# First stage of a two-stage convolution kernel: the load of X in six gated batches, and TensorE's sums of X moved behind the first round

**Profile.** One profiled execution on the slowest core, in us unless ns is written; L12 is line 12 of the kernel. 1 busy time (PEld: TensorE's weight loads), 2 busy tenths in 40 slices (PEclk: granted clock), 3 DMA queues, 4 the chain that ended last, 5 costly groups with the idle time before them and its releaser, 6 DMA issues.

```text
span 12943.2 us, 485526 instructions
## 1 busy us (share of the span) xinstructions
PE 11032.0 (85%) x210378; PEld 4936.7 (38%) x210378; DVE 10815.0 (84%) x8174; ACT 9995.6 (77%) x6534; POOL 704.4 (5%) x1160
## 2 busy tenths in 40 slices
PE   6777758888888888888888888888888888888888
PEld 2333323334344433334333433343433334433433
DVE  3444439999999999998999988899998999999998
ACT  4555548888888888888888887888888888888887
POOL 3333320000000000000000000000000000000000
PEclk8888879999999999999999999999999999999999
DMA  6566635655555555555555555555555555555654
GB/s 158 164 167 169 169 101 122 132 123 114 126 132 127 119 120 129 130 122 114 129 131 123 122 120 131 116 122 127 132 125 114 124 132 127 122 118 128 132 126 99
DMA packets 796528, 1662.84 MB, mean 128 GB/s; under 512 B 178225, under 2 KB 178578, under 8 KB 745458
## 3 DMA queue, kind: packets, MB, share of 16 engines
q1 hardware_dynamic: 737394, 1499.36, 52.7%
q0 software_dynamic: 57344, 134.33, 2.9%
HBM read 961.66 MB, written 671.10 MB: 126 GB/s over the span
## 4 chain that ended last, share of the span: by engine, by line
PE 57%; DVE 13%; issue 10%; SPq 3%; ACT 2%; DMA 1%; DVEq 0%; ACTq 0%
PE acc L1190 30%; PE acc L1269 11%; PE ln L1190 6%; PE ln L1225 4%; DVE prod L1105 3%; PE ln L1215 3%; DVE ud L1064 2%; PE ln L1228 2%; DVE fo L1041 2%; DVE uz L1064 2%; DVE yd L1089 2%; DVE yd L1081 2%; DMA yd<-ysc 1%; PE acc L1279 1%; ACT anchor L823 1%
## 5 line engine op out<-in xcount | busy, mean ns | idle before, releaser
L1105 DVE SCALAR_TENSOR_TENSOR prod<-ratio,prod 128x2048 f32<-128x2048 f32 x2048 | 4684.1, 2287 | 217.1 <-PE acc L1190 69.3
L1105 DVE SCALAR_TENSOR_TENSOR prod<-ratio,anchor 128x2048 f32<-128x2048 f32 x1024 | 2341.8, 2287 | 217.1 <-PE acc L1190 117.4
L1190 PE MATMUL acc<-prod,cst 32*32 32x512 f32 x49152 | 2416.0, 648 | 44.4 <-issue 35.8
L823 ACT ACTIVATE anchor<-anchor 128x2048 f32<-128x2048 f32 x1024 | 1943.1, 1898 | 0.1
L434 PE MATMUL pc<-X,gband 32*32 32x512 f32 x24320 | 1235.9, 724 | 251.6 <-DVE Y L359 136.2
L359 DVE SCALAR_TENSOR_TENSOR Y<-smap,nrm,pc 128x512 f32<-128x512 f32 (+1 forms) x768 | 529.8, 742 | 970.0 <-PE pc L434 969.4
L1190 PE MATMUL acc<-anchor,cst 32*32 32x512 f32 x16384 | 857.9, 681 | 485.1 <-DVE yd L1089 238.9
L1190 PEld LDWEIGHTS acc<-prod,cst 32*32 32x32 f32 x49152 | 913.9, 107 | 847.1 <-issue 666.9
L1190 PE MATMUL acc<-prod,wa 32*32 32x512 f32 x24576 | 1007.2, 599 | 0.0
L1215 PE MATMUL ln<-sq,s 128*32 128x256 f32 (+1 forms) x9216 | 704.6, 417 | 341.2 <-ACT sq L840 149.8
L1190 PE MATMUL acc<-prod,wd 32*32 32x512 f32 x24576 | 980.1, 598 | 0.4 <-issue 0.4
(11 more groups left out here) (177 smaller groups left out, 17735.9 us busy)
## 6 DMA issues: line engine op xcount, KB each, us to landing
xt<-y SPq DMA_DIRECT2D x512, 256.0 KB, 4.4
ysc<-y SPq DMA_DIRECT2D x1024, 128.0 KB, 2.9
yd<-ysc SPq DMA_DIRECT2D x256, 512.0 KB, 5.7
ya<-ysc SPq DMA_DIRECT2D x512, 256.0 KB, 5.8
asc<-ya SPq DMA_DIRECT2D x512, 256.0 KB, 3.9
dsc<-yd SPq DMA_DIRECT2D x256, 512.0 KB, 4.4
yd<-dsc SPq DMA_DIRECT2D x1024, 128.0 KB, 4.5
z<-asc SPq DMA_DIRECT2D x1024, 128.0 KB, 7.5
```

Source lines behind the costliest of these rows:

```text
L823: A(anchor[i][:, :], anchor[i][:, :], ACT.Exp, scale=-1.0).then_inc(anchor_ready, 1)
L1105: STT(out=prod[slot][:, :], in0=ratio[name][:, :], scalar=RATIO_MAX, in1=src[:, :], op0=ALU.min, op1=ALU.mult).then_inc(prod_ready, 1)
L1190: ins = MM(dst[32 * j:32 * j + 32, q, :], weights[32 * q:32 * q + 32, :], src[32 * q:32 * q + 32, 512 * j:512 * j + 512], start=start, sto ...
```

**Old kernel.**

- time, median of 2 runs: 12917.08 us (12905.98 to 12928.18)
- profiled execution, its own time: 12944.9 us
- span of the profiled execution: 12943.2 us
- granted TensorE clock, mean: 0.949
- busy over the span: PE 85%, PEld 38%, DVE 84%, ACT 77%, POOL 5%
- one pass of ScalarE over X (L221, L224): 4505 ns, 4503 ns
- one squaring of Y on ScalarE (L229), its read: 1912 ns, 187 ns
- one eviction on VectorE (L359): 742 ns
- one start of a store on GpSimd (L207): 597 ns
- one group of stage 1: starts and bytes of the X load: 8 starts, 2 x (60 + 576 + 512 + 20) KB

**Computes.**

```python
def _L0_conv_ref(X, kernel, stride, padding):
    ...
    Xf = X.reshape(B * C, 1, H, W)
    out = lax.conv_general_dilated(Xf, kernel[None, None, :, :], window_strides=(stride, stride), padding=[(padding, padding), (padding, padding)], dimension_numbers=('NCHW', 'OIHW', 'NCHW'))
    ...
def _gn(v, G=16, eps=1e-5):
    B_, C_, H_, W_ = v.shape
    g = v.reshape(B_, G, C_ // G, H_, W_)
    m = jnp.mean(g, axis=(2, 3, 4), keepdims=True)
    s = jnp.var(g, axis=(2, 3, 4), keepdims=True)
    return ((g - m) / jnp.sqrt(s + eps)).reshape(v.shape)
...
x = x + _L0_conv_ref(_gn(x), L0_conv_kernel, 1, 2)
x = x + _L1_conv_ref(_gn(x), ...)
```

**Change tried.** The four loads of each channel become a load of the two edge pieces and six of up to three blocks each, so a group takes 16 starts in place of 8. After the start (edge pieces and the first batch) SyncE waits, for groups from the fifth on, until VectorE has evicted units 1, 4, 5, 8 and 9 of the group that is being convolved before it starts the next two or three pieces. TensorE's `sums1` of the next group, with its wait for ScalarE's squares, moves from ahead of the first round to behind it.

```diff
--- before.py
+++ after.py
@@ -134,7 +134,7 @@
         gn2_stored = sem("gn2_stored")
 
         block = c1.enter_context(nc.Block())
-        LOADS = 8
+        LOADS = 16
         FULL = NBI - 1 - NS
 
         def stores():
@@ -167,18 +167,49 @@
 
             sp.wait_ge(cleared, NX)
 
+            def edge_rows(k, n, s):
+                p0, img, done = 64 * s, xg[n, s], x_loaded[k]
+                sp.dma_start(X[k][p0 + 2:p0 + 32, 0, 2:W + 2], img[0:BR + 2, :]).then_inc(done, 16)
+                sp.dma_start(X[k][p0 + 32:p0 + 34 + LAST, FULL, 2:W + 2], img[H - LAST - 2:H, :]).then_inc(done, 16)
+
+            def upper_rows(k, n, s, a, b):
+                p0, img = 64 * s, xg[n, s]
+                src = bass.AP(tensor=img.tensor, offset=img.offset + (BR * a - 2) * W, ap=[[W, 32], [BR * W, b - a], [1, W]])
+                sp.dma_start(X[k][p0:p0 + 32, a:b, 2:W + 2], src).then_inc(x_loaded[k], 16)
+
+            def lower_rows(k, n, s, a, b):
+                p0, img = 64 * s, xg[n, s]
+                src = bass.AP(tensor=img.tensor, offset=img.offset + (BR * (NS + a) - 2) * W, ap=[[W, 32], [BR * W, b - a], [1, W]])
+                sp.dma_start(X[k][p0 + 32:p0 + 64, a:b, 2:W + 2], src).then_inc(x_loaded[k], 16)
+
+            def units(n, u):
+
+                if not isinstance(n, int):
+                    sp.wait_ge(y_ready, UNITS * (n - NX + 1) + u)
+
+            U, L = (1, 4, 7, NS), (0, 3, 6, FULL)
+
             def load(k, n):
 
                 for s in range(2):
-                    p0 = 64 * s
-                    img = xg[n, s]
-                    done = x_loaded[k]
-                    sp.dma_start(X[k][p0 + 2:p0 + 32, 0, 2:W + 2], img[0:BR + 2, :]).then_inc(done, 16)
-                    src = bass.AP(tensor=img.tensor, offset=img.offset + (BR - 2) * W, ap=[[W, 32], [BR * W, NS - 1], [1, W]])
-                    sp.dma_start(X[k][p0:p0 + 32, 1:NS, 2:W + 2], src).then_inc(done, 16)
-                    src = bass.AP(tensor=img.tensor, offset=img.offset + (BR * NS - 2) * W, ap=[[W, 32], [BR * W, FULL], [1, W]])
-                    sp.dma_start(X[k][p0 + 32:p0 + 64, 0:FULL, 2:W + 2], src).then_inc(done, 16)
-                    sp.dma_start(X[k][p0 + 32:p0 + 34 + LAST, FULL, 2:W + 2], img[H - LAST - 2:H, :]).then_inc(done, 16)
+                    edge_rows(k, n, s)
+                upper_rows(k, n, 0, U[0], U[1])
+                units(n, 1)
+                upper_rows(k, n, 0, U[1], U[2])
+                upper_rows(k, n, 0, U[2], U[3])
+                units(n, 4)
+                lower_rows(k, n, 0, L[0], L[1])
+                lower_rows(k, n, 0, L[1], L[2])
+                units(n, 5)
+                lower_rows(k, n, 0, L[2], L[3])
+                upper_rows(k, n, 1, U[0], U[1])
+                upper_rows(k, n, 1, U[1], U[2])
+                units(n, 8)
+                upper_rows(k, n, 1, U[2], U[3])
+                lower_rows(k, n, 1, L[0], L[1])
+                units(n, 9)
+                lower_rows(k, n, 1, L[1], L[2])
+                lower_rows(k, n, 1, L[2], L[3])
 
             for k in range(NX):
                 load(k, k)
@@ -450,10 +481,10 @@
 
             def group(k, n, more):
                 gate(gband_ready, n + 1)
-                if more:
-                    pe.wait_ge(x_sums, n + 2)
-                    sums1(k + 1)
                 for r in range(ROUNDS):
+                    if r == 1 and more:
+                        pe.wait_ge(x_sums, n + 2)
+                        sums1(k + 1)
 
                     free = UNITS * n + 4 * r + 4 - 6
                     if isinstance(n, int) and free <= 0:
```

**Predicted.** TensorE, kept from its work, was taken to pace the first stage; losing the 3.4 us wait and 2 to 3 us of stops and slow clock, 6.3 us off 62 groups, gave 12917 - 390 = 12527, stated as 12525 us, range 12360 to 12730.

**Effect.** Faster: a run takes 2.8% less time than it did.

The changed kernel takes 12558.04 us (median of 2 runs, 12538.48 to 12577.6) where the kernel before takes 12917.08 us: 359 us less, ratio 0.9723 with a 95% interval of 0.9687 to 0.9759. The forecast was 12525 us, range 12360 to 12730. The profiled execution has a span of 12575.9 us.

A forecast was written before the change was run, and what follows sets the result against it.

The forecast's parts named there:

- The stage's bound: First stage: TensorE paces it but is kept from its work; undisturbed with VectorE waits about 14.5 us of a 27.3 us group.
- Stops by the load: First stage: about 1.8 us issue stops in 41 of 51 groups, read as instructions late behind X's load and the stores.
- the spreading of bytes into the idle part of the group: Load of X, same bytes in the DMA engines' idle time: removes perhaps half of issue stops and slow clock, 2 to 3 us.
- The wait for the squares: Group's start: TensorE's 3.4 us wait for ScalarE's squares goes; if only that went, 12706 us, within 2% (chance 0.20).
- The remaining sum: First stage: 21 us a group expected, 6.3 us off 62 groups, 390 us, giving 12527 us.
- The other side: Last batches lie behind the next store burst, ScalarE's pass over X starts late, group 0.5 us longer: 12950 us; slower 0.03.

**Why the prediction was right.**

**Main cause.** In the first stage TensorE was kept from its work by two things. At the start of each of the 64 groups it waited for ScalarE's squares of X, and the load of X stopped it within its rounds; behind both its clock fell to half. A group went from 27.2 to 21.2 us, and TensorE's time accounts for all of it: 3.3 us less of waiting for the squares, 1.1 less of stops that the profile marks as issue, which means that it shows nothing TensorE waits for (2.1 to 1.0), and 2.6 less for the same matmuls (19.7 to 17.1, at a mean clock of 0.96 after 0.85), against 1.0 more of waits for VectorE (2.1 to 3.1). 62 x 6.0 = 372 us is the measured gain of 359 us within what the count allows. With the sums moved alone the kernel took 12840.82 us (95 us less), with the new load alone 12735.78 us (200 us less).

**The stage's bound: right that TensorE paces it by being stopped, wrong in size.** The prediction held that TensorE's work with its waits for VectorE is only about 14.5 us of a group, by taking a rate of 79 matmul records in 2 us for a full round of 160, so 4.1 us. Undisturbed groups at clock 1.00 took 19.4 us after the change: 15.9 of work and 3.5 of waits. A full round took 5.5 us. 79 in 2 us is the rate of short stretches, not of a round. The prediction's own terms, 14.5 + 3.4 + 1.8 + 3, make 22.7 us and not the 27.3 of a group, which it didn't say. The forecast was spared this, since it took its gain off the 27.3. But a group of 21.2 us is within 2 us of what TensorE and its waits for VectorE need, and neither floor that was named (ScalarE's 15.7 us, 16 us of the DMA engines) is the next limit.

**Stops by the load: right, and shown.** The prediction read the stops marked as issue as instructions arriving late behind the load of X. With the load cut to a fifth (0.4 in place of 2.3 MB a group), and all else as before, there was no such stop in 43 groups, and the kernel took 12712.21 us with its wait for ScalarE still in place. With the new load alone the stops fell to 0.2 us of a group. That the load causes the stops within a round is shown. That it does so by holding up the instruction stream is only argued: the profile has a queue of kind instruction (28.97 MB over the whole span before) on the same DMA engines, and no run changed that queue by itself. The Trainium skill names such transfers too (CRC Debugging, Comparing the Two Runs: "The sequencer instruction-refill DMAs: queue 14"). This case's traces differ in the number: they show nearly all such bytes on queue 8, and 0.18 MB on queue 14.

**How the load was tamed: not the way that was forecast.** The prediction credited the spreading of bytes into the idle part of the group. Beside small pieces the gates that were to do this are worth nothing that can be measured: without them the kernel took 12579.44 us, ratio 0.9729 (0.9711 to 0.9746), beside 0.9723 (0.9687 to 0.9759) with them. What pays is cutting the load into more and smaller starts, 192 KB in place of 576 and 512 KB: with the sums moved and no gates, that alone (the edge pieces go first as well) took 12840.82 us down to 12579.44. Gates with whole pieces gave 12682.52 us, better than no gates, with stops of 2.5 us of a group. Small pieces also come spread out a little by themselves: SyncE's 16 starts took 11 us with no wait in the program, where the 8 starts of whole pieces took 4 us. How much of the gain is this and how much the size is not separated. The stores' time to landing does not explain it: its median was 6.0 us beside whole pieces in a burst and 4.3 beside gated ones, 5.1 beside small ones without gates and 3.3 with them, and the last two kernels took the same time. How a DMA engine takes turns between queues was not tried; the Trainium skill (DMA: Bandwidth & Descriptors, Queues, rings and completion order) says that an engine goes round the queues and drains a whole packet of descriptors from one before it switches. No trace here shows the turns, or whether a larger start makes them longer.

**The wait for the squares: right in kind, wrong in size.** The prediction took 3.4 us a group off for it and named 12706 us if only that went. With only that moved, a group became 1.7 us shorter. Under the wait lay another, of 1.6 us for VectorE's evictions, which the prediction left out; and TensorE met the load's burst with more stops. Waits for VectorE rose from 2.1 to 3.4 us of a group and issue stops from 2.1 to 3.1, 2.3 together, while the matmuls themselves took 0.6 less. Beside the small pieces the same move gave more, 2.6 us: 23.8 us of a group with the new load alone, 21.2 with both.

**The remaining sum: right in total, and partly by luck.** The prediction expected 3.4 us from the wait and 2 to 3 from stops and slow clock, and named 6.3 and a group of 21 us. Measured, the wait gave 3.3 less 1.0 of new waits for VectorE, so 2.3, and stops and busy time gave 1.1 + 2.6 = 3.7. The two misses have opposite signs and nearly cancel. One term was missing: the slow clock also follows the wait for ScalarE. With little of X loaded, and no burst near, the clock was 0.50 in the first round behind the wait in one group after another, and that round took 7.0 us or more in place of 5.5. So taking the wait away gives back clock too. It is a clock of 1.2 GHz, one of the two levels that the Trainium skill gives (TensorE: Matmul & The Clock Gate, The HAM clock gate), and the traces agree: single stretches are at 0.50 or 1.00, or on the way between.

**The other side: did not come.** The prediction's way to a longer group was the last batches lying behind the stores, so that ScalarE's pass over X starts late. After the change ScalarE's waits from 400 to 1400 us were all for evicted Y, none for X: in the group at 1019 us its sum pass over X began as soon as the squaring of Y ahead of it was read out. A pass still takes 4504 ns, and ScalarE was busy 15.1 us of a group of 21.2.

**Left open.** About 1.0 us of issue stops a group remains with the change. Most of it is not spread over the groups: 34 of the 46.1 us in the stretch from 400 to 1400 us are eight stops of 3.8 to 4.9 us, each at the start of a pass of TensorE's loop of four groups, and three more passes start with 3.3 to 3.7 us that the profile puts down to VectorE. The first group behind the loop had none, though it uses the same buffer and has the DMA engines busy at share 0.82. So what is left stands where the loop turns; that the turn causes it is not shown. Its size changes with the load (up to 7.5 us with gated whole pieces, 2.1 to 3.9 with small pieces and no gates). Why was not tried; a kernel with more groups in a pass of the loop would test it.

**What to carry to other kernels.**

When an engine stands still for "issue" while the DMA engines are full and its clock is halved after it, try smaller DMA starts before pacing them with semaphores: cutting pieces of 576 KB into 192 KB gave the whole gain here without any gate. Before you price the removal of a wait, look for the wait under it: of 3.4 us only 1.8 were free here, since VectorE was not ready either. The price of an idle stretch is the stretch and the slow clock behind it. Take an engine's undisturbed time for a piece of work from a whole undisturbed piece, not from its fastest 2 us: 19.4 us by the one, 14.5 by the other. And list the stops by their place in the program: the mean of 1.0 us a group hid that most of it stands at every fourth group.

**What was not expected of the hardware.**

- Without gates, starts of 192 KB pieces took up to 2 us each on SyncE, where the shortest took 0.32 us: 16 starts in 11 us. Eight starts with pieces of up to 576 KB were all given in 4 us, though they carry the same bytes.
- A full set of DMA engines does not by itself stop TensorE. With small pieces and no gates it did 79 records in the 2 us from 1028 us, near the fastest seen (83 to 85), with the DMA engines at share 1.03 and 394 GB/s. With whole pieces and the sums moved it did 77 in the 2 us from 1034 us at share 1.07 and 197 GB/s, and 7 in the 2 us from 1038 us, at share 1.06 and 205 GB/s.
- With small pieces and gates, the long stops stood at the start of each pass of TensorE's loop (eleven of eleven from 400 to 1400 us, 3.3 to 4.9 us), and not at the first group behind the loop.
